# Four neighbouring tokens on each partition instead of tokens 128 apart, in a gated scan followed by a binarised feed-forward layer

**Profile.** One profiled execution on the slowest core, in us unless ns is written; L12 is line 12 of the kernel. 1 busy time (PEld: TensorE's weight loads), 2 busy tenths in 40 slices (PEclk: granted clock), 3 DMA queues, 4 the chain that ended last, 5 costly groups with the idle time before them and its releaser, 6 DMA issues.

```text
span 72.2 us, 1208 instructions
## 1 busy us (share of the span) xinstructions
PE 62.4 (86%) x370; PEld 51.4 (71%) x370; DVE 56.6 (78%) x170; ACT 50.9 (70%) x99; POOL 23.7 (33%) x46
## 2 busy tenths in 40 slices
PE   1999999999999999994999999946999999999000
PEld 1985874487458988963886989926989998998000
DVE  0348779999999999995599999993993469588950
ACT  6135789998979988469999999365499427973100
POOL 4080794000000006922600005835417002867530
PEclk9999999999999999999999999999999999999999
DMA  0869996000000000000000000000000300006322
GB/s 0 207 202 350 284 331 190 0 0 0 0 5 0 0 9 0 0 0 5 0 0 0 0 0 9 0 0 0 0 0 0 124 21 0 9 0 197 98 73 73
DMA packets 6886, 3.95 MB, mean 55 GB/s; under 512 B 736, under 2 KB 6496, under 8 KB 6880
## 3 DMA queue, kind: packets, MB, share of 16 engines
q1 hardware_dynamic: 6880, 3.87, 18.8%
HBM read 2.82 MB, written 1.05 MB: 54 GB/s over the span
## 4 chain that ended last, share of the span: by engine, by line
PE 52%; DVE 21%; POOL 10%; ACT 7%; issue 5%; POOLq 1%; DVEq 0%
PE rows L647 12%; PE wide L599 10%; PE wide L663 5%; DVE s L807 5%; PE wide L550 4%; DVE stats L821 4%; PE wide L556 4%; PE wide L551 4%; POOL rstd L294 4%; ACT x L412 3%; PE wide L635 3%; PE wide L637 3%; PE rows L613 2%; POOL minus_m L299 2%; DVE s L798 2%
## 5 line engine op out<-in xcount | busy, mean ns | idle before, releaser
L647 PEld LDWEIGHTS rows<-bw2T,hid 128*128 128x128 f32 x128 | 14.9, 192 | 0.3
L647 PE MATMUL rows<-bw2T,hid 128*128 128x128 f32 x128 | 15.0, 275 | 0.0
L299 POOL TENSOR_SCALAR minus_m<-mv 128x4 f32<-128x4 f32 (+1 forms) x6 | 2.6, 440 | 34.6 <-DVE mv L824 34.6
L369 ACT ACTIVATE hid<-wide,b_sb,alpha 128x512 f32<-128x512 f32 x16 | 11.5, 775 | 2.8 <-PE wide L637 2.8
L807 DVE TENSOR_TENSOR_SCAN s<-lam,s 128x256 f32<-128x256 f32 x16 | 10.1, 672 | 0.0
L294 POOL TENSOR_TENSOR rstd<-vare,minus_half 128x4 f32<-128x4 f32 (+1 forms) x9 | 8.9, 983 | 0.8
L550 PE MATMUL wide<-hT_hi,win_lo 128*128 128x512 f32 (+1 forms) x20 | 8.1, 417 | 0.0
L613 PEld LDWEIGHTS rows<-wout_sb,gated 128*128 128x128 f32 x64 | 7.6, 192 | 0.4 <-DVE gated L816 0.2
L613 PE MATMUL rows<-wout_sb,gated 128*128 128x128 f32 x64 | 7.8, 276 | 0.0
L821 DVE BATCH_NORM_STATS2 stats<-v 128x6 f32<-128x128 f32 x32 | 7.3, 283 | 0.4
L599 PE MATMUL wide<-u,wdt_sb 128*128 128x512 f32 x16 | 7.4, 597 | 0.1
(11 more groups left out here) (76 smaller groups left out, 122.2 us busy)
## 6 DMA issues: line engine op xcount, KB each, us to landing
x_sb<-in_x SPq DMA_DIRECT2D x3, 256.0 KB, 4.2
w_sb<-in_w SPq DMA_DIRECT2D x2, 256.0 KB, 5.2
out_y<-y SPq DMA_DIRECT2D x2, 256.0 KB, 2.3
out_y<-y SPq DMA_DIRECT2D x4, 128.0 KB, 1.8
x_sb<-in_x SPq DMA_DIRECT2D x2, 128.0 KB, 2.2
win_sb<-in_W_inT SPq DMA_DIRECT2D x1, 256.0 KB, 2.9
wdt_sb<-in_W_dtT SPq DMA_DIRECT2D x1, 256.0 KB, 4.4
w2T_sb<-in_w2T SPq DMA_DIRECT2D x1, 256.0 KB, 4.6
```

The costliest lines, as they stand in the source:

```text
L369: nc.scalar.activation(dst, wide[i % BANKS][:], func, **more).then_inc(chunk_taken, 1)
L647: last = nc.tensor.matmul(rows[n % ROW_BANKS][:, j - a], hid[:, g % 2, c, j * P:(j + 1) * P], bw2T[:, c], start=(c == 0), stop=(c == HC - 1))
```

**Timings so far.**

- median of 3 runs: 74.74 us (74.04 to 75.24)
- profiled execution, its own time: 74.04 us
- its span: 72.2 us
- TensorE matmul busy: 62.4 us (86%), 370 instructions
- VectorE busy: 56.6 us (78%), 170 instructions
- ScalarE busy: 50.9 us (70%), 99 instructions
- GpSimd busy: 23.7 us (33%), 46 instructions
- DMA packets: 6886, 3.95 MB; 6496 of them under 2 KB

**Task.**

```python
h = x * rsqrt(mean(x * x, -1) + EPS) * w_norm
u, z = split(einsum('bkd,ed->bke', h, W_in))          # 256 + 256 channels
u = silu(u)
lam = sigmoid(einsum('bki,ji->bkj', u, W_dt) + b_dt)
s[t] = lam[t] * s[t-1] + (1 - lam[t]) * u[t]          # scan over the 256 tokens of a sequence
y = einsum('bki,di->bkd', s * silu(z), W_out)
x = layernorm(x + (x + y))
bw = mean(abs(w), 1) * sign(w)                        # for w1 (512 x 128) and w2 (128 x 512)
x = layernorm(x + gelu(x @ bw1.T + b1) @ bw2.T + b2)
```

**Change tried.** In a group of 512 tokens, partition p held tokens p, 128 + p, 256 + p and 384 + p. It now holds tokens 4p to 4p + 3, in memory one run of 2 KB. The transposed tiles then hold every fourth token, and the evictions write them in the order of time into hT, with a step of four elements. The first projections of half a group read and write pairs of columns, four apart. The gating reads in the order of time and writes tile by tile, so that its inner step is 128 elements.

```diff
-    def half_of(hT, half):
-        return hT[:, half * JH * P:(half + 1) * JH * P]
+    def in_time(hT, half=None):
+        tiles = hT.rearrange("d (p j) -> d j p", j=J)
+        return tiles if half is None else tiles[:, half * JH:(half + 1) * JH]
...
-        gated = sb("gated", [P, 2, C, GT])
+        gated = sb("gated", [P, 2, C, J, P])
...
-        x_dram = x.rearrange("(g j p) d -> g p j d", p=P, j=J)
-        out_dram = out.rearrange("(g j p) d -> g p j d", p=P, j=J)
+        x_dram = x.rearrange("(g p j) d -> g p j d", p=P, j=J)
+        out_dram = out.rearrange("(g p j) d -> g p j d", p=P, j=J)
...
-                nc.scalar.activation(hT_hi[:, g % 2], turn[:], ACT.Copy, scale=wnorm_sb[:, 0:1]).then_inc(hThi_ready, 1)
+                nc.scalar.activation(in_time(hT_hi[:, g % 2]), turn[:].rearrange("d (j p) -> d j p", j=J),
+                                     ACT.Copy, scale=wnorm_sb[:, 0:1]).then_inc(hThi_ready, 1)
...
                 if half is not None:
-                    dst, h = half_of(dst, half), half_of(h, half)
+                    at = slice(half * JH, (half + 1) * JH)
+                    dst, h = (a.rearrange("d (p j) -> d p j", j=J)[:, :, at] for a in (dst, h))
...
-                        last = nc.tensor.matmul(rows[n % ROW_BANKS][:, j], gated[:, g % 2, k, j * P:(j + 1) * P], wout_sb[:, k],
+                        last = nc.tensor.matmul(rows[n % ROW_BANKS][:, j], gated[:, g % 2, k, j], wout_sb[:, k],
...
-                nc.vector.scalar_tensor_tensor(out=hT_lo[:, g % 2], in0=turn[:], scalar=wnorm_sb[:, 0:1],
-                                               in1=hT_hi[:, g % 2].bitcast(F32),
+                nc.vector.scalar_tensor_tensor(out=in_time(hT_lo[:, g % 2]),
+                                               in0=turn[:].rearrange("d (j p) -> d j p", j=J),
+                                               scalar=wnorm_sb[:, 0:1], in1=in_time(hT_hi[:, g % 2].bitcast(F32)),
...
-                nc.vector.tensor_tensor(gated[:, g % 2], s[:, g % 2], z[:, g], ALU.mult).then_inc(gated_ready, 1)
+                at = "d c (p j) -> d c p j"
+                nc.vector.tensor_tensor(gated[:, g % 2].rearrange("d c j p -> d c p j"), s[:, g % 2].rearrange(at, j=J),
+                                        z[:, g].rearrange(at, j=J), ALU.mult).then_inc(gated_ready, 1)
```

More of the change, by code:

```diff
@@ L357, in norm_weight @@
                     act.wait_ge(chunk_ready, read_last("uz", g - 2))
-                nc.scalar.activation(hT_hi[:, g % 2], turn[:], ACT.Copy, scale=wnorm_sb[:, 0:1]).then_inc(hThi_ready, 1)
+                nc.scalar.activation(in_time(hT_hi[:, g % 2]), turn[:].rearrange("d (j p) -> d j p", j=J),
+                                     ACT.Copy, scale=wnorm_sb[:, 0:1]).then_inc(hThi_ready, 1)
             def norm_weight_first(half):
                 act.wait_ge([xT_first_ready, xT_ready][half], 1)
-                nc.scalar.activation(half_of(hT_hi[:, 0], half), turn_first[half], ACT.Copy,
-                                     scale=wnorm_sb[:, 0:1]).then_inc([hThi_first_ready, hThi_ready][half], 1)
+                nc.scalar.activation(in_time(hT_hi[:, 0], half), turn_first[half].rearrange("d (j p) -> d j p", j=JH),
+                                     ACT.Copy, scale=wnorm_sb[:, 0:1]).then_inc([hThi_first_ready, hThi_ready][half], 1)
             def take(key, dst, func, **more):
@@ L757, in norm_weight_low_first @@
                 dve.wait_ge([hThi_first_ready, hThi_ready][half], 1)
-                nc.vector.scalar_tensor_tensor(out=half_of(hT_lo[:, 0], half), in0=turn_first[half],
-                                               scalar=wnorm_sb[:, 0:1], in1=half_of(hT_hi[:, 0].bitcast(F32), half),
+                nc.vector.scalar_tensor_tensor(out=in_time(hT_lo[:, 0], half),
+                                               in0=turn_first[half].rearrange("d (j p) -> d j p", j=JH),
+                                               scalar=wnorm_sb[:, 0:1], in1=in_time(hT_hi[:, 0].bitcast(F32), half),
                                                op0=ALU.mult, op1=ALU.subtract
```

**Estimate beforehand.** The prediction took TensorE as the bound ahead of the middle, a chain across VectorE, ScalarE and TensorE from 25 to 50 us, and latency at both ends. Savings at first load and last store: 74.74 - 0.5 = 74.2 us, range 73.0 to 77.5.

**Outcome.** Run time went up by 6.7%.

The changed kernel took 79.3 us, against 74.5 us for the kernel before in the same runs: a ratio of 1.0675, 95% interval 1.0624 to 1.0727. The profiled execution has a span of 77.6 us (72.2 us before).

What follows compares the result with a forecast made beforehand.

Steps and rivals of the forecast that it cites:

- longer pieces in the first load: At the head, x's first load in pieces of up to 2 KB instead of 512 bytes: 0.2 to 0.3 us saved.
- the last store: At the tail, the kernel's end waits for the last 128 KB store; longer pieces save 0.2 to 0.3 us.
- the earlier arrival of the later loads: Ahead of the middle, later x tiles landing sooner end no wait of TensorE, which is full there: no gain.
- I take the strided writes to keep that pace: hT and gating writes: strided, still near one element per cycle, 0.744 us per 512 columns and 1.213 us for 1024.
- The slower side: Whole kernel: the outcome slower by over 2%, given a chance of 0.30.
- strongest rival: Gatings and hT writes: VectorE and ScalarE at half pace when strided, time 77.7 us; slower by over 2% had chance 0.30.

**Why the prediction was wrong.**

The main cause of the measured outcome is that strided operands do not run at the pace of contiguous ones, on any of the three engines that got them, and that most of the added time lay on the path. With the gating contiguous again the kernel took 76.7 us in place of 79.3 us; with hT and the half-group matmuls contiguous again, 76.0 us; with only the memory layout changed, and every operand in the chip contiguous, 73.6 us against 74.5 us before.

- **The gain of the layout had the right sign and about the right size, in part by luck.** The prediction had about 0.5 us less, half of it from longer pieces in the first load and half from the last store. The layout alone gave 0.9 us of median and 0.5 us of span (72.2 to 71.7 us). But the first 128 KB loads of x landed in 2.1 us in place of 2.2 us, and the 128 KB stores in 1.7 us in place of 1.8 us, so each end gave about 0.1 us. The rest came from where the prediction saw nothing to gain, as it held that the earlier arrival of the later loads ends no wait of TensorE: ScalarE's wait for the 1 KB b_dt (the bias of the gate), queued behind them, ended at 8.44 in place of 9.25 us, and the first gate matmul moved from 10.52 to 9.93 us. At the last 48 output matmuls 0.39 us of these 0.59 us were left (61.13 to 60.74 us). In other executions with the same loads this wait ended between 8.70 and 9.44 us, so how much of it the layout brings is open.
- **The step that failed: "I take the strided writes to keep that pace".** It took contiguous durations (0.744 us for 512 columns, 1.213 us for 1024) for strided ones, without a row that showed a stride. Measured: the gating 1.213 to 1.981 us, (1981 - 1213) / 1024 = 0.75 ns more per element; hT_lo 0.744 to 1.160 us, 0.81 ns more; ScalarE's hT_hi 0.682 to 1.199 us, 1.01 ns more. The Trainium skill, page "Vector Engine (DVE) Microarchitecture Reference", section "Measured stream behaviour on trn2", says that a VectorE port runs at full rate only on runs of at least two adjacent 4-byte words that start on an 8-byte boundary, and states 1.71 ns per column for a destination that hops 4 KiB every element, against 1.054 ns contiguous. The gating, whose destination hops 512 bytes, agrees nearly: 0.75 ns more per element, by the trace, where the page has 0.66 ns.
- **The slower side was named, with too low a price.** As its strongest rival the prediction priced half pace at 1.07 us more for each gating and 0.5 us for each hT_lo, some 6 us of VectorE, of which 3.5 us would count: 77.7 us. VectorE grew by less, 4 x 0.77 + 3 x 0.42 + 0.4 for the two halves = 4.7 us. But this sum had no term for TensorE, and none for the head, the first 16 us. The 16 half-group matmuls of 256 columns went from one every 0.12 us to one every 0.23 us: made contiguous alone, they gave back 1.2 us. Matmuls and hT evictions contiguous together gave back 3.3 us, so some 2.1 us, by difference, were the evictions on ScalarE and VectorE. Of these 3.3 us, 2.0 us had been lost in the first 16 us, where TensorE had been busy throughout (8.03 us of the 8.10 us from 6.50 to 14.60 us) and had no slack to give.
- **VectorE's slack was overrated.** It was busy 22.6 of 25.0 us in the middle stage, and the rival's price let 3.5 of 6 us count. In fact 2.6 us of the gatings' 3.1 us returned when they were made contiguous. A second way led from them to the end: a GpSimd instruction of 0.23 us, started inside a gating, ended only with it, so that it took 1.12 us before and 1.79 us after (1.12 us again with the gating contiguous), and the layer norm of another group waited for it. The Trainium skill, page "SBUF — State Buffer", section "SBUF: two separate sides", calls the port pair that VectorE and GpSimd share an exclusive lock, which a VectorE instruction with two SBUF inputs can hold against a GpSimd instruction that reads SBUF; the loser blocks. The trace fits this: gating has two SBUF inputs.
- **Slower loads and stores are not the cause:** the layout alone made the kernel faster, 73.6 us against 74.5 us.

What stays open: the evictions' share of 2.1 us is a difference of two runs, not a run of its own, and ScalarE's and VectorE's parts in it were not separated. Nor is it known what the write of pairs to PSUM would cost the half-group matmuls alone: with contiguous writes and paired reads they already started only every 0.23 us.

**What to carry to other kernels.**

A layout that is better for DMA is paid wherever the old order has to be restored in the chip: price each operand that becomes strided, on the engine that reads or writes it, before counting the gain, and turn first to where the trace has no slack. Moving the stride from the write to the read is no way out; here the gating cost the same, 2.016 us against 1.981 us, and the kernel took 80.6 us in place of 79.3 us. When a VectorE instruction with two SBUF inputs grows, look also at the GpSimd instructions that start during it.

**What the runs showed of the hardware that was not expected.**

- TensorE, reading 256 moving columns as 128 adjacent pairs, one pair every 16 bytes, took as long as for twice as many contiguous columns: a start every 0.23 us against 0.12 us for 256 contiguous ones and 0.23 us for 512. The write to PSUM was contiguous in that run, the clock at 2.4 GHz. The Trainium skill, page "SBUF — State Buffer", in the section on the DMA port swizzle, says that full bandwidth needs at least two hits per 16-byte line, and that each crossing to a new line pays a penalty. The pairs have two hits in every line, and these matmuls still ran at half the rate: two hits were not enough here.
- VectorE loses about the same whether the stride is in one destination (512 bytes, 0.75 ns per element) or in both sources (16 bytes, 2.016 us for 1024 elements, (2016 - 1213) / 1024 = 0.78 ns).
- A GpSimd instruction on four values per partition took 0.23 us alone and 4.25 us when it started inside a strided-read gating, with more VectorE instructions right behind. Behind the strided-write gating the same VectorE instructions followed, and it took 1.79 us; the difference is not explained. With the strided reads TensorE then idled 3.30 us and came back at a granted clock of 0.51 for the next 3 us, the level of 1.2 GHz; its 512-column matmuls started every 0.43 us instead of 0.23 us. TensorE's work behind this wait started 1.96 us later than in the changed kernel, and the last 48 output matmuls 1.05 us later (67.66 against 66.61 us). This is the likely place of the 1.3 us that this kernel lost to the changed one; no run took it away to prove it.
